# Gated cross-attention and a 15-expert MoE: chunks unrolled, the opening and the end rearranged

## The diff under test

All chunks are written out, with no hardware loops. The context is loaded with eight consecutive rows on a partition, and the copies after its transposes put the columns back in order. Chunk 0's 16 matrices are copied inside the chip by VectorE and ScalarE (chunk 1's by ScalarE), where chunk 0 read them in place and chunk 1 by DMA. Chunk 0's second norm goes in two halves of two tiles, on VectorE. The first products of chunk 0 are issued ahead of its router's answer. The first four experts' gates are spread by products, where it was six. W1 and W2 are loaded and split in pieces, on VectorE and GpSimd. The shared expert's t moves from VectorE to ScalarE, VectorE's t_lo pieces go from four to three a chunk, and adding epsilon to the variance moves to GpSimd. Input chunks have a load each. The offsets of y open a chunk's sum instead of ending it (but for chunk 0). The last y is copied, transposed, added and stored in halves, over two queues. Thirty transposes of the identity are issued ahead of the first context transpose. The diff, cut to its core:

```diff
-            load_x(sp, 0, 1, x_loaded[0], range(0, 2))
...
+                rows = ctx_w.rearrange("m o d -> (m o) d")[n * ROWS * P:(n + 1) * ROWS * P, :]
+                sp.dma_start(ctx_raw[:, n, :, :].rearrange("p j d -> p (j d)"),
+                             rows.rearrange("(p j) d -> p (j d)", j=ROWS)).then_inc(ctx_loaded[n], 16)
...
+            sp.dma_start(w1_raw[:, 1:8, :], eW1[0:7].rearrange("e d h -> d e h")).then_inc(w1_loaded[0], 16)
...
+            spread_gates(0, range(DIRECT, DIRECT + 1))
+            sp.wait_ge(w1_lo_dve, len(W1_LO_DVE))
+            sp.wait_ge(w1_lo_pool, len(W1_LO_POOL))
+            spread_gates(0, range(DIRECT + 1, len(GROUP)))
...
+    GROUP = [range(0, 2), range(2, 4), range(4, 8), range(8, 11), range(11, E)]
...
+    W1_LO_POOL = [(0, 2), (2, 4), (4, 6), (6, 8), (8, 10), (10, 12)]
+    W1_LO_DVE = [(12, 16)]
+    W2_LO_POOL = [(4, 6), (6, 8)]
+    W2_LO_DVE = [(0, 4), (8, 12), (12, 16)]
...
+            keep_awake(30, y_bank)
+            for m in range(CTX_BANKS):
                 transpose_ctx(m)
+                if m == 3:
+                    transpose_xn(0)
+                if m == 5:
+                    transpose_xn(1)
+            cross_first(0)
+            cross_first(1)
+            transpose_first(0)
...
+            transpose_first(1)
+            first_two()
+            first(0, 2)
+            first(0, 3)
+            cross(1)
+            first(0, 4)
+            transpose_gates(0)
+            spread_directly(0)
+            second(0, 0)
+            spread_directly(1)
...
+            def first_two():
+
+                pe.wait_ge(first_hi, 2)
+                pe.wait_ge(w1_hi_made, 1)
+                for u in range(2):
+                    nc.tensor.matmul(z[u][:, :], w1_hi[:, u, :], x2_hi[0][:, :], start=True, stop=False)
+                router(0)
...
+            pool.wait_ge(first_normed, 2)
+            for n in range(0, 4):
+                lo_w1(n)
+            pool.wait_ge(gates_done, 1)
+            pool.wait_ge(w2_lo_dve, 1)
+            for n in range(len(W2_LO_POOL)):
+                lo_w2(n)
+            for n in range(4, len(W1_LO_POOL)):
+                lo_w1(n)
...
+            def norm_first(half):
+                two = (2 * half, 2 * half + 1)
+                dve.wait_ge(first_rstd, half + 1)
...
+                for i in two:
+                    last = nc.vector.tensor_scalar(xn2[:, i, :], x_sb[:, i, :], mean_var2[:, i, 0:1],
+                                                   rstd2[:, i:i + 1], ALU.subtract, ALU.mult)
...
+            def shared_t(c):
...
+                nc.scalar.activation(t[0], z[0][:, :], ACT.Relu, bias=biasT[:, 0, E:NE]).then_inc(t0_ready, 1)
...
+            for half in range(2):
+                own = slice(half * HALF, half * HALF + HALF)
+                nc.scalar.activation(y_sb[:, own], y_bank[:, own], ACT.Copy).then_inc(y_copied, 1)
+            act.wait_ge(out_ready, LAST + 2)
             for q in range(Q):
...
+                act.dma_start(rows, out_sb[LAST % 2][32 * q:32 * q + 32, 2:4, :]).then_inc(out_stored[LAST % 2], 16)
```

More of the change, by code:

```diff
@@ L66, in gated_moe_block @@
     NCHUNK = S // POS
+    LAST = NCHUNK - 1
     P = 128
     H = sW1.shape[1]
[L69 removed]
+    assert D == P and H == P and NB == 32 and NMAT == 32 and NE == 16 and NCHUNK >= 4
     Z_BANKS = 4
@@ L109, in gated_moe_block, with dve_lo, on_dve, lo_count @@
     DIRECT = 2
     DIRECT_EXPERTS = range(0, GROUP[DIRECT - 1][-1] + 1)
-    DIRECT_AT = [0, 0, 1, 2, 3, 4]
     EW = E + 8 - TOPK
[L115 to L120, removed]
+    def dve_lo(c):
+        return [0, 1, 5] if c == 0 else [11, 13, 15] if c == LAST else [2, 10, 13]
+    def on_dve(c, u):
+        return u in dve_lo(c)
+    def lo_count(c, u, dve):
+        return sum(on_dve(b, v) == dve for b in range(c) for v in range(NE)) +\
+            sum(on_dve(c, v) == dve for v in range(u + 1))
@@ L242, in gated_moe_block @@
         block = ctx.enter_context(nc.Block())
[L244 to L252, removed]
+        CTX_BANKS = NMAT // TILES
@@ new lines, in tiles_of, with span_of, t_made, load_x @@
+        def tiles_of(c, i=0, n=TILES):
+            return x_sb[:, c * TILES + i:c * TILES + i + n, :].rearrange("p i d -> p (i d)")
+        def span_of(c):
+            return slice(c * TILES, c * TILES + TILES)
+        def t_made(c, u):
+            return c * E + u
+        def load_x(eng, c):
+            for q in range(Q):
+                rows = x.rearrange("b (c q i) d -> c q b (i d)", q=Q, i=TILES)[c, q, :, :]
+                eng.dma_start(tiles_of(c)[32 * q:32 * q + 32, :], rows).then_inc(x_loaded[c], 16)
@@ L255, in _, with gather @@
         @block.sync
         def _(sp):
[L257 to L271, removed]
+            def gather(c, own=range(POS)):
+                if own[0] == 0 and c == 2:
+                    sp.wait_ge(first_cross, 2)
+                if own[0] == 0 and c > 2:
+                    sp.wait_ge(att_done, c - 2)
+                at = nc.values_load_multi_w_load_instructions(
+                    idx[0:1, c * POS + own[0]:c * POS + own[-1] + 1], engines=(sp.engine,), min_val=0,
+                    max_val=NMAT - 1, skip_runtime_bounds_check_because="brought into range on the chip")[1]
@@ L280, in write_gates @@
[L280 to L297, removed]
+                sp.wait_ge(gatesT_copied, c + 1)
@@ L354, in _ @@
-            beside((0, 0))
-            with sp.Fori(0, LOOPS) as k:
-                for r in (1, 2):
-                    beside((k, r))
-            for n, c in enumerate(TAIL[:-1]):
-                beside(c, len(TAIL) - n)
-            store(before(TAIL[-1]))
-            store(TAIL[-1])
-            for p in range(2):
-                sp.wait_ge(out_stored[p], 16 * Q * (NCHUNK // 2))
+            sp.dma_start(w2_raw[:, 0, :], sW2).then_inc(w2_loaded[0], 16)
+            sp.dma_start(w2_raw[:, 1:8, :], eW2[0:7].rearrange("e h d -> h e d")).then_inc(w2_loaded[0], 16)
@@ new lines, in _ @@
+            spread_gates(0, range(DIRECT, DIRECT + 1))
+            sp.wait_ge(w1_lo_dve, len(W1_LO_DVE))
+            sp.wait_ge(w1_lo_pool, len(W1_LO_POOL))
+            spread_gates(0, range(DIRECT + 1, len(GROUP)))
+            gather(2, range(10, POS))
+            for c in range(4, NCHUNK):
+                load_x(sp, c)
+            for c in range(NCHUNK):
+                if c + 3 < NCHUNK:
+                    gather(c + 3, range(0, POS // 2))
+                if c > 0:
+                    store(c - 1)
+                if c + 1 < NCHUNK:
+                    write_gates(c + 1)
+                    spread_gates(c + 1, range(0, len(GROUP) - 1))
+                if c + 3 < NCHUNK:
+                    gather(c + 3, range(POS // 2, POS))
+                if c + 1 < NCHUNK:
+                    spread_gates(c + 1, range(len(GROUP) - 1, len(GROUP)))
@@ L366, in _ @@
+            sp.wait_ge(out_ready, LAST + 1)
+            for q in range(Q):
+                rows = out[:, LAST * POS + TILES * q:LAST * POS + TILES * q + 2, :]
+                sp.dma_start(rows, out_sb[LAST % 2][32 * q:32 * q + 32, 0:2, :]).then_inc(out_stored[LAST % 2], 16)
+            sp.wait_ge(out_stored[0], 16 * Q * (NCHUNK // 2))
+            sp.wait_ge(out_stored[1], 16 * Q * (NCHUNK // 2 + 1))
         @block.gpsimd
@@ new lines, in _ @@
+            for n in range(len(W2_LO_POOL)):
+                lo_w2(n)
+            for n in range(4, len(W1_LO_POOL)):
+                lo_w1(n)
+            for c in range(NCHUNK):
+                for u in range(NE):
+                    for f, at_step in plan(c):
+                        if at_step.get("rsqrt1") == u:
+                            rsqrt1(f)
+                        if at_step.get("rsqrt2") == u:
+                            rsqrt2(f)
+                    if not on_dve(c, u):
+                        low(c, u)
@@ new lines, in transpose_xn @@
+            def transpose_xn(c):
+                bank = SECOND_FLIP if c == 1 else flip_bank
+                if c < 2:
+                    pe.wait_ge(xn_early, c + 1)
+                else:
+                    pe.wait_ge(x2_hi_made, c - 1)
+                    pe.wait_ge(x2_lo_made, c - 1)
+                    pe.wait_ge(ln1_done, 2 * (c - 1))
+                source = xn2 if c == 1 else xn
+                for i in range(TILES):
+                    mm = nc.tensor.transpose(bank[:, i * P:(i + 1) * P], source[:, i, :], ident[:, :])
+                mm.then_inc(xn_transposed, 1)
@@ new lines, in cross_first @@
+            def cross_first(half):
+                if half == 0:
+                    pe.wait_ge(xnT_copied, 1)
+                for i in (2 * half, 2 * half + 1):
+                    pe.wait_ge(picked_dve, i + 1)
+                    pe.wait_ge(picked_act, i + 1)
+                    for q in range(Q):
+                        mm = nc.tensor.matmul(first_att[half][32 * q:32 * q + 32, i * D:(i + 1) * D],
```

(257 more changed lines are left out.)

1002 lines of the change are left out of this document (455 added, 547 removed).

## The program it belongs to

```python
# x (32, 128, 128): batch, position, feature; ctx_1024 (32, 128, 128); itok (128,): a matrix for each position
xa = einsum('bsd,sod->bso', layernorm(x), ctx_1024[itok])
x = x + tanh(g_xattn[0]) * xa
n = layernorm(x)
shared = relu(n @ sW1 + sb1) @ sW2 + sb2
probs = softmax(n @ router_W + router_b)             # 15 experts
cw = probs where among the top 3, else 0
h = relu(einsum('nd,edh->neh', n, eW1) + eb1)
routed = einsum('ned,ne->nd', einsum('neh,ehd->ned', h, eW2) + eb2, cw)
x = x + tanh(g_ffn[0]) * (shared + routed)
```

## Baseline

| | before |
|---|---|
| time, median of 3 | 266.29 us (265.63 to 267.07) |
| span of the profiled execution | 264.0 us (its own time is not listed apart from the runs) |
| TensorE busy | 237.7 us (90%) |
| VectorE busy | 198.2 us (75%) |
| GpSimd busy | 150.5 us (57%) |
| ScalarE busy | 135.6 us (51%) |
| TensorE's share of the chain that ended last | 59% |

### Profiler output for the unedited kernel

The page is one execution under the profiler, slowest core; times in us unless marked ns, Lnnn a source line. Parts: engine busy times, 40 slices in busy tenths (PEclk is TensorE's granted clock), DMA queues, the critical chain, the costliest instruction groups (busy, mean ns, idle before and its releaser), DMA issues.

```text
span 264.0 us, 5117 instructions
## 1 busy us (share of the span) xinstructions
PE 237.7 (90%) x1297; PEld 191.5 (73%) x1297; DVE 198.2 (75%) x556; ACT 135.6 (51%) x259; POOL 150.5 (57%) x128
## 2 busy tenths in 40 slices
PE   0886559897999999999999999999999989999992
PEld 0786547665877888788878887888888868887881
DVE  4356885999996988698859976997698868766641
ACT  1454407834565377537752775277537544444430
POOL 5106332656765468546853685369547855675760
PEclk9998555997999999999999999999999999999999
DMA  6999923930993069706960696059406911770101
GB/s 169 240 273 227 212 81 95 322 108 13 344 312 94 12 188 351 258 12 192 363 235 9 175 369 245 8 171 367 176 15 206 357 66 44 260 338 2 41 1 40
DMA packets 32423, 46.14 MB, mean 175 GB/s; under 512 B 3833, under 2 KB 26394, under 8 KB 29458
## 3 DMA queue, kind: packets, MB, share of 16 engines
q1 hardware_dynamic: 32016, 45.77, 55.2%
q10 hardware_dynamic: 386, 0.13, 0.3%
HBM read 36.21 MB, written 2.34 MB: 146 GB/s over the span
## 4 chain that ended last, share of the span: by engine, by line
PE 59%; DVE 14%; POOL 7%; issue 7%; SPq 5%; ACT 4%; DMA 2%; ACTq 0%; DVEq 0%; POOLq 0%
PE y_bank L441 9%; PE z L441 9%; PE y_bank L442 9%; PE y_bank L443 8%; PE z L443 8%; PE z L442 8%; POOL t_lo L426 6%; DVE t_all L989 2%; PE att_bank L470 2%; ACT xn L686 2%; SPq L317 2%; DVE bn L842 2%; DMA x_sb<-in_x 2%; DVE shift L858 1%; PE flip_bank L495 1%
## 5 line engine op out<-in xcount | busy, mean ns | idle before, releaser
L426 POOL TENSOR_TENSOR t_lo<-t_all,t_hi 128x512 fp32r<-128x512 f32 x96 | 125.6, 1316 | 76.4 <-ACT t_hi L755 67.4
L755 ACT ACTIVATE t_hi<-t_all 128x512 fp32r<-128x512 f32 x128 | 79.4, 628 | 91.7 <-DVE t_all L989 81.9
L989 DVE SCALAR_TENSOR_TENSOR t_all<-z,neg_b1T,gates_all 128x512 f32<-128x512 f32 x120 | 87.6, 745 | 26.1 <-PE z L443 22.5
L441 PE MATMUL z<-x_hi,w_hi 128*128 128x512 f32 x128 | 54.9, 429 | 0.0
L441 PE MATMUL y_bank<-t_hi,w_hi 128*128 128x512 f32 x128 | 51.8, 404 | 1.3 <-ACT y_sb L731 1.3
L443 PE MATMUL z<-x_hi,w_lo 128*128 128x512 f32 x128 | 51.5, 402 | 0.0
L442 PE MATMUL y_bank<-t_lo,w_hi 128*128 128x512 f32 x128 | 51.1, 399 | 0.0
L442 PE MATMUL z<-x_lo,w_hi 128*128 128x512 f32 x128 | 51.0, 399 | 0.0
L443 PE MATMUL y_bank<-t_hi,w_lo 128*128 128x512 f32 x128 | 50.8, 397 | 0.0
L998 DVE TENSOR_TENSOR t_lo<-t_all,t_hi 128x512 fp32r<-128x512 f32 x32 | 25.7, 802 | 7.1 <-ACT t_hi L755 6.9
L390 POOL TENSOR_TENSOR rstd<-var_eps,minus_half 128x4 f32<-128x4 f32 x16 | 17.1, 1066 | 24.4 <-DVE var_eps L853 14.5
(11 more groups left out here) (102 smaller groups left out, 243.1 us busy)
## 6 DMA issues: line engine op xcount, KB each, us to landing
gates_all<-gates_scratch SPq DMA_DIRECT2D x15, 1024.0 KB, 7.3
gates_all<-gates_scratch SPq DMA_DIRECT2D x8, 1280.0 KB, 7.4
ctx_of_pos<-ctxT SPq DMA_DIRECT2D x112, 64.0 KB, 4.9
gates_all<-gates_scratch SPq DMA_DIRECT2D x7, 512.0 KB, 4.3
gates_all<-in_ctx SPq DMA_DIRECT2D x4, 512.0 KB, 8.1
out_dram<-out_sb SPq DMA_DIRECT2D x32, 64.0 KB, 1.7
x_sb<-in_x SPq DMA_DIRECT2D x4, 384.0 KB, 9.2
gates_all<-in_L_ffn_eW SPq DMA_DIRECT2D x1, 960.0 KB, 6.4
```

The lines of the kernel that those rows point to most:

```text
L426: pool.tensor_tensor(t_lo[n][:, :], t[n], t_hi[n][:, :].bitcast(F32), ALU.subtract).then_inc(t_lo_made_pool, 1)
L441: nc.tensor.matmul(ps_out, wh, xh, start=start, stop=False)
L755: nc.scalar.activation(t_hi[n][:, :], t[n], ACT.Copy).then_inc(t_hi_made, 1)
L989: nc.vector.scalar_tensor_tensor(t[n], z[u % Z_BANKS][:, :], neg_b1T[:, u:u + 1], gates_all[:, u - 1, :], ALU.max, ALU.mult).then_inc(t_re ...
```

## Measured

The edit hardly moved the run time (+0.43%).

| | before | after |
|---|---|---|
| time, median of 17 runs each | 265.96 us | 267.62 us |
| ratio, 95% interval | | 1.0043 (1.0025 to 1.0062) |
| span of the profiled execution (its own time after: 267.4 us) | 264.0 us | 265.6 us |

The kernel is 0.4% slower; 255.5 us had been forecast. The first table gives busy us (instructions) of each engine by stretch of the changed kernel, the granted clock, DMA share and GB/s. The lower row answers to the earlier trace rows.

The account below looks back on a forecast made before the run. The prediction took TensorE to bound the kernel once expert steps run. It summed 266.3 - 11 (opening) + 4 (waits) - 1.2 (end) = 258.1, less about 2.5 for products already done: about 255.5 us, range 249 to 261 us.

Parts of the forecast that it names:

- TensorE bounds the later chunks: Once expert steps run: TensorE busy all 30 us from 100 to 130 us at full clock, its six 512-column products unchanged.
- The opening: Before the first gates: their transpose moves from 38.84 to about 28 us, about 11 us earlier, 8.9 from three named pieces.
- 13.5 forecast: Opening's lead: about 11 us from the gates' transpose, plus about 2.5 us for products already done when gates arrive.
- I allow 3 to 5 us of waits in chunks 0 and 1: Chunks 0 and 1: gates and weight halves due sooner give back 3 to 5 us, some at half clock; 4 summed.
- The strongest other side, 268 us: Chunks 0 and 1 starve on weight splits, gate broadcasts and low clock; opening's gain lost, some 2 us more; slower 0.07.
- The end: Before the last store: y copy (0.61 us) and add (0.75 us), in halves on two queues, save about 1.2 us.
- No other chunk changes: Chunks besides the opening's first one or two and the end stay as they are; their work off TensorE is hidden.

## Looking back

### Why the prediction was wrong

The main cause: the new opening reaches step 5 of the first chunk 11.2 us earlier (at 38.41 us instead of 49.58), and the first two chunks then lose 15.0 us against the old ones. There TensorE, which takes its work in order, stands at work whose operands other engines have not made yet, runs at half clock behind two of these waits, and has work that stood in the opening before. From step 5 of chunk 0 to step 0 of chunk 1 the old kernel takes 22.0 us, the new one 35.9. Of these 13.9 us:

- TensorE idles 5.8 us more.
- Stretches at about half clock (granted 0.50 to 0.53) last 10.2 us instead of 3.5. That costs about 3.0 us more, an estimate: the busy time in them times the missing share of the clock.
- The offset products (W2 of each expert times its bias, for the offsets of y) stood in the opening, while the chain of waits ran through other engines. Now they take 3.1 us (three groups, each putting the next product back by about 1.03 us).
- The transposes of chunk 1's second norm and its router's products stood ahead of step 5 and now come behind it: 1.25 us at full clock. Two products for the gates more and three for y fewer make 0.2 us less.

That is 12.9 of 13.9 us; the rest is not split further. In chunk 1 TensorE idles 1.3 us more, and the lead falls by another 1.2 us.

Runs bear out the kind of cause, not its whole size. VectorE's order changed, fillers (transposes of the identity that nobody reads) ahead of three of TensorE's waits and a later transpose of the offsets took back 4 to 5 us together; leaving 12 of the 15 offset products out, in a run of its own, took back 2.1. The rest of the 15.0 us is read from the traces alone.

- **TensorE bounds the later chunks: held.** From 93 to 257 us it is busy for 163.2 of 164 us at full clock.
- **The opening: near in the sum, wrong in its parts.** It was said that the first gates' transpose moves from 38.8 to about 28 us, 11 us earlier, with 2.5 us more from products done ahead; 8.9 of the 11 us were a late input and two slow VectorE instructions. The transpose moved to 35.0 us, 3.8 us earlier. The late input was chunk 1's, which VectorE took ahead of chunk 0's cross product. With it out of the way, VectorE adds that cross product only 0.7 us earlier (21.24 us instead of 21.92), and the chain of waits now runs through chunk 0's own input, which comes later: VectorE begins its statistics at 9.29 us instead of 5.84. TensorE stands 4.9 us for the norm behind them, with half the context's transposes queued. With chunk 0's input loaded first, VectorE stood 5.05 us for chunk 1's input and the norm came no earlier. The other 3.1 us were won between the add and the gates.
- **The lead of 11.2 us at step 5, against 13.5 forecast, is partly luck.** Besides the 3.8 us at the gates' transpose, 7.4 us of it lie between the gates and step 5. There the first products of five steps were done ahead, but about 2.0 us are chunk 1's transposes, a 0.7 us wait and its router's products, which were put off, not saved.
- **"I allow 3 to 5 us of waits in chunks 0 and 1": this step failed.** The loss was 15.0 us, from 11.2 us ahead at step 5 of chunk 0 to 3.9 us behind at step 9 of chunk 1. The allowance was put down to late gates and weight splits, and the work that the opening had held was put at nothing: the offset products alone take 3.1 us. TensorE reaches the router of chunk 1 and waits 2.6 us, because VectorE has a weight piece and another chunk's shift ahead of the operand; the clock is then at half for 6.7 us. With these two moved behind it, and no work taken out, the kernel took 264.4 us instead of 267.6 (ratio to the kernel before 0.994, 0.991 to 0.998). With the fillers alone it took 265.7 us, with 12 of the 15 offset products left out 265.6. Order, fillers and a later transpose of the offsets together took 262.5 us (0.989, 0.981 to 0.997).
- **The strongest other side, 268 us: near in time (267.6 us), half right in mechanism.** It said that chunk 0 starves, held to the old schedule by GpSimd's weight splits and the gate broadcasts, with a low clock, and gives the whole gain back. The gain was given back and the clock was part of it. Leaving most of the splits out brought 1.5 to 2.2 us. The broadcasts were not late: from 36 to 95 us VectorE, which multiplies by them, has no wait for a transfer.
- **The end: 1.2 us forecast, 0.6 measured** from the start of the last expert's products to the end of the span (6.8 us before, 6.2 after). The last copy of y and its add took 0.61 and 0.75 us; done in halves, each pair of halves overlapping, they can save about 0.7 us, so 1.2 was too much from these alone. In halves, 0.39 and 0.48 us of them are left in the chain.
- **"No other chunk changes": nearly.** From step 9 of chunk 1 to the last expert's products the new kernel gains 1.7 us, which the sum lacked.

With the measured terms the sum closes: -11.17 + 15.03 - 1.67 - 0.59 = 1.60 us, the difference of the spans.

The Trainium skill, in "TensorE: Matmul & The Clock Gate" (HAM oscillation), says that waits between stretches of products can drop TensorE to its lower clock. The trace agrees: the granted clock is 0.50 of full from 52.9 to 59.6 us, behind the 2.6 us wait, and it is 1.00 from 53 to 60 us in the run with VectorE's order changed, where that wait is 0.48 us.

### What to carry to other kernels

A lead won in the opening is worth what the next stage lets through: before it is put into a sum, follow the first steps behind it on every queue and look for work that is asked for earlier than the queue of its maker reaches it. Where TensorE takes its work in order, a side task placed one step too early costs its wait and, as here behind 2.0 and 2.6 us, can cost a stretch at half clock after it. When idle time ahead of a stage vanishes, find where the work that filled it has gone; the offsets moved from there onto TensorE's busiest stretch.

### What the hardware showed beyond that

A tiny VectorE instruction can take as long as GpSimd's large one. The shift of four columns, whose inputs both lie in SBUF, took 1.22 us beside GpSimd's t_lo:

```profile
50.13 1.26 POOL L398 TENSOR_TENSOR t_lo<-t_all,t_hi 128x512 fp32r<-128x512 f32 x1
```

This t_lo ended at 51.39 us and the shift at 51.41. A later shift, from 75.17 us, took 1.25 us and ended at 76.42, beside a t_lo that ended at 76.40. One at 45.63 us took 0.15 us; it fell where one t_lo ended (45.73 us) and the next began. In the Trainium skill, "SBUF — State Buffer" (Who interferes with whom) says that a VectorE instruction with two SBUF inputs contends with a GpSimd instruction that reads SBUF, over ports that one of them holds at a time, and the trace agrees. The gated t, with one input from PSUM, took its usual time beside GpSimd's work: 0.73 us from 44.98 us, inside a t_lo that ran from 44.46 to 45.73. The shift of 2.31 us in the old opening is a like case: it ended at 27.70 us, beside a weight split of GpSimd that ran from 25.32 to 27.67.
